# Key loop: the keys' latent by four fp32 products from the context as loaded, the key shift on ScalarE, new orders

**Profile.** The page is one execution under the profiler, slowest core; times in us unless marked ns, Lnnn a source line. Parts: engine busy times, 40 slices in busy tenths (PEclk is TensorE's granted clock), DMA queues, the critical chain, the costliest instruction groups (busy, mean ns, idle before and its releaser), DMA issues. The chain is left out here.

```text
span 1461.5 us, 26236 instructions
## 1 busy us (share of the span) xinstructions
PE 1362.0 (93%) x8368; PEld 1073.4 (73%) x8386; DVE 1011.6 (69%) x2793; ACT 758.8 (52%) x1602; POOL 707.1 (48%) x562
## 2 busy tenths in 40 slices
PE   7899967899999999999999999699999997799997
PEld 6688856788888888888888887577777775344443
DVE  6633326777777777777777774577777775688885
ACT  3444435676666666666767673222222221466664
POOL 1023346777777777777777772122222221244442
PEclk9999978999999999999999999799999998899999
DMA  7525453334344434443434430711111110000000
GB/s 254 168 115 231 187 220 121 123 124 135 125 136 131 137 124 137 127 132 125 140 124 129 131 110 15 284 42 43 43 43 43 43 44 0 1 22 22 22 22 29
DMA packets 95622, 153.62 MB, mean 105 GB/s; under 512 B 9168, under 2 KB 67408, under 8 KB 93520
## 3 DMA queue, kind: packets, MB, share of 16 engines
q1 hardware_dynamic: 95568, 152.92, 30.8%
HBM read 119.33 MB, written 33.55 MB: 105 GB/s over the span
## 5 line engine op out<-in xcount | busy, mean ns | idle before, releaser
L971 PE MATMUL ps<-wvo,yt 128*128 128x512 f32 x768 | 207.6, 407 | 1.6 <-DVE yt L718 1.6
L650 POOL TENSOR_TENSOR pr<-pr,rinv 128x1024 f32<-128x1024 f32 x64 | 121.2, 1894 | 159.7 <-ACT dist L829 150.8
L971 PEld LDWEIGHTS ps<-wvo,yt 128*128 128x128 f32 x768 | 139.2, 188 | 33.4 <-issue 5.0
L1364 PE MATMUL s_ps<-self_wqkv,s_xnt 128*128 128x512 f32 x576 | 145.8, 407 | 1.6 <-ACT s_xnt L1301 1.5
L634 POOL TENSOR_TENSOR cxs<-cx,cxs 128x1028 fp32r<-128x1028 f32 x64 | 140.4, 2194 | 0.9 <-ACT cxs L807 0.8
L820 ACT ACTIVATE pr<-pr,nb 128x256 f32<-128x256 f32 x256 | 127.5, 502 | 7.2 <-DVE nb L738 7.2
L925 PE MATMUL ps<-kvt,qn 128*128 128x256 f32 x768 | 128.8, 291 | 0.0
L1364 PEld LDWEIGHTS s_ps<-self_wqkv,s_xnt 128*128 128x128 f32 x576 | 109.1, 194 | 26.0 <-ACT self_wqkv L1341 1.9
L1140 POOL TENSOR_TENSOR s_pr<-s_pr,s_rinv 128x512 f32<-128x512 f32 x16 | 16.8, 1050 | 212.6 <-DVE s_rinv L1214 212.6
L904 PEld LDWEIGHTS ps<-cxs,wkvc 128*128 128x128 f32 x768 | 102.6, 192 | 17.9 <-POOL cxs L634 12.2
L904 PE MATMUL ps<-cxs,wkvc 128*128 128x258 f32 x768 | 104.5, 286 | 12.0 <-POOL cxs L634 12.0
(11 more groups left out here) (211 smaller groups left out, 3390.3 us busy)
## 6 DMA issues: line engine op xcount, KB each, us to landing
cx<-in_ctxT SPq DMA_DIRECT2D x64, 514.0 KB, 3.9
qn_d<-qn_st SPq DMA_DIRECT2D x8, 2048.0 KB, 6.3
qn_l<-qn_d SPq DMA_DIRECT2D x128, 128.0 KB, 2.1
qr_l<-qr_d SPq DMA_DIRECT2D x128, 128.0 KB, 2.8
wch<-in_Wffn SPq DMA_DIRECT2D x64, 192.0 KB, 2.8
wraw<-in_Wffn SPq DMA_DIRECT2D x16, 768.0 KB, 4.6
qr_d<-ln_buf SPq DMA_DIRECT2D x16, 512.0 KB, 4.8
ln_buf<-in_x SPq DMA_DIRECT2D x16, 256.0 KB, 4.0
```

The lines of the kernel that those rows point to most:

```text
L650: pool.tensor_tensor(pr[:, u], pr[:, u], rinv[:, u, :].rearrange("p (a b) -> p a b", b=1).to_broadcast([P, 4, LM]), ALU.mult).then_inc(pr_ ...
L971: last = pe.matmul(CB, yt[:, ty, b, k, :], wvo[:, a, head(k), :], start=(k + i == 0), stop=(k == H - 1 and i == 2))
L1364: last = pe.matmul(bank, xnt[:, a, c, :], wqkv[:, b, i, c, :], start=(k + c == 0), stop=(k + c == 2 + DC - 1))
```

**Old kernel.**

| | us |
|---|---|
| time, median of 3 runs | 1463.86 (1463.01 to 1466.33) |
| the profiled execution's own time | 1463.38 |
| its span in the trace | 1461.5 |
| TensorE busy | 1362.0 (93% of the span) |
| VectorE busy | 1011.6 (69%) |
| ScalarE busy | 758.8 (52%) |
| GpSimd busy | 707.1 (48%) |

**Computes.**

```python
kv_c = kv @ W_kvc                      # 257 x 512 @ 512 x 128: the keys' latent
q_c = q @ W_dq
k_nope = (kv_c @ W_uk).reshape(b, lk, H, HD)
v = (kv_c @ W_uv).reshape(b, lk, H, HD)
k_rope = _rope(kv_c @ W_kr, lk)
scores = (einsum(q_nope, k_nope) + einsum(q_rope, k_rope)) * scale
scores = where((k_ids <= seg) & (k_ids >= seg - 8), scores, NEG)
out = einsum(softmax(scores), v).reshape(b, lq, H * HD) @ W_o
```

**Change tried.**

- The latent is made by four fp32 products (weights and context as loaded) in place of twelve fp32r products; the copies and subtractions that split the context and these weights are gone, as is the buffer `cxs`. TensorE waits for the context's transfer itself.
- The latent of the next batch is made before the values' product, not after it. The rotary product takes the two parts that need only the latent's high part first.
- The shift of the rotated keys by the last key, a VectorE instruction over 257 columns, becomes a ScalarE activation over 256 columns, with the negated last key as bias.
- VectorE and ScalarE take their work of a step in a new order.

```diff
@@ query_stage, sync
-                sp.dma_start(wkvc_st, Wkvc.rearrange("p c n -> p (c n)")).then_inc(wraw_in, 16)
+                sp.dma_start(wkvc[:], Wkvc).then_inc(wraw_in, 16)
@@ query_stage, vector and scalar
-                dve.tensor_tensor(wkvc[:, 1].rearrange("p c n -> p (c n)"), wkvc_st,
-                                  wkvc[:, 0].rearrange("p c n -> p (c n)").bitcast(F32), ALU.subtract)
...
-                act.copy(wkvc[:, 0].rearrange("p c n -> p (c n)"), wkvc_st)
@@ key_stage, sync
-                            sp.wait_ge(cxl_s, n - 1)
+                            sp.wait_ge(kv_done, n - 1)
@@ key_stage, gpsimd
-                def context_low(m, u):
-                    pool.wait_ge(cxh_s, m + 1)
-                    pool.tensor_tensor(cxs[:, u, 1, :, 0:LK], cx[:, u, :].rearrange("p (c n) -> p c n", c=DC),
-                                       cxs[:, u, 0, :, 0:LK].bitcast(F32), ALU.subtract).then_inc(cxl_s, 1)
@@ key_stage, vector
-                    dve.scalar_tensor_tensor(kp[:, 0:LM], KR[:, 0:LM], KR[:, LM:LK], tk[:, 0:LM], ALU.add, ALU.mult)
-                    dve.tensor_tensor(kp[:, LM:LK], KR[:, LM:LK], tk[:, LM:LK], ALU.mult).then_inc(kp_s, 1)
-                    dve.wait_ge(kp_s, 2 * n + 1)
-                    dve.tensor_scalar(kps[:], kp[:], kp[:, LM:LK], None, ALU.subtract).then_inc(kp_s, 1)
+                    dve.scalar_tensor_tensor(kp[:], KR[:, 0:LM], KR[:, LM:LK], tk[:, 0:LM], ALU.add, ALU.mult)
+                    dve.scalar_tensor_tensor(kp_last[:], KR[:, LM:LK], -1.0, tk[:, LM:LK], ALU.mult, ALU.mult).then_inc(kp_s, 1)
...
+                        latent_keys(n, j)
+                        if one:
+                            total(n - 1, 1 - u)
+                        rotary_keys(n)
                         if three:
                             tile, jb = back_tile(t, j)
                             out_low(n - 3, tile, (s // 4 + (0 if j == 3 else 1)) % 2, jb)
-                        latent_keys(n, j)
-                        rotary_keys(n)
                         if j == 2 and not (isinstance(p, int) and t < 2):
                             residual(t - 2, s // 4, 16 * p)
-                        weight_sum(p, n, s)
-                        if one:
-                            total(n - 1, 1 - u)
+                        if two:
+                            probs_low(n - 2, 0)
                         rotary_keys_low(n)
                         if two:
-                            probs_low(n - 2, 0)
                             probs_low(n - 2, 1)
+                        weight_sum(p, n, s)
                         masked_scores(n, u)
@@ key_stage, scalar
-                def context_high(m, loads, u):
-                    act.wait_ge(cx_in[u], loads)
-                    after(act, kv_done, m - 1)
-                    act.copy(cxs[:, u, 0, :, 0:LK], cx[:, u, :].rearrange("p (c n) -> p c n", c=DC)).then_inc(cxh_s, 1)
...
+                def shifted_keys(n):
+                    act.wait_ge(kp_s, n + 1)
+                    act.activation(kps[:], kp[:], ACT.Identity, bias=kp_last[:, 0:1]).then_inc(kps_s, 1)
...
+                        if one:
+                            exps(n - 1, 1 - u, (s - 1) % 8)
                         if three:
                             out_high(n - 3, t if j == 3 else t - 1, (s // 4 + (0 if j == 3 else 1)) % 2, (j + 1) % 4)
-                        if one:
-                            exps(n - 1, 1 - u, (s - 1) % 8, (0, 1))
                         copy_keys(n, j)
-                        if one:
-                            exps(n - 1, 1 - u, (s - 1) % 8, (2, 3))
+                        shifted_keys(n)
                         if two:
                             copy_probs(n - 2, 0)
                         rotary_keys_high(n)
@@ key_stage, tensor
-                    pe.wait_ge(cxl_s, m + 1)
+                    pe.wait_ge(cx_in[u], loads)
                     after(pe, kvt_s, m)
-                    for i, (a, b) in enumerate(SPLIT):
-                        for c in range(DC):
-                            last = pe.matmul(KV[:, 0:LK + 1], wkvc[:, a, c, :], cxs[:, u, b, c, :],
-                                             start=(i + c == 0), stop=(i == 2 and c == DC - 1))
+                    for c in range(DC):
+                        last = pe.matmul(KV[:, 0:LK], wkvc[:, c, :], cx[:, u, c * LK:(c + 1) * LK],
+                                         start=(c == 0), stop=(c == DC - 1))
...
-                    pe.wait_ge(kvt_s, n + 1)
+                    pe.wait_ge(kvh_s, n + 1)
                     after(pe, krl_s, n)
-                    for i, (a, b) in enumerate(SPLIT):
+                    for i, (a, b) in enumerate(((0, 0), (1, 0), (0, 1))):
+                        if b:
+                            pe.wait_ge(kvt_s, n + 1)
...
-                    pe.wait_ge(kp_s, 2 * n + 2)
-                    pe.matmul(KR[:, 0:LM], fold[:], kps[:, 0:LM], start=True, stop=True).then_inc(fold_s, 1)
+                    pe.wait_ge(kps_s, n + 1)
+                    pe.matmul(KR[:, 0:LM], fold[:], kps[:], start=True, stop=True).then_inc(fold_s, 1)
...
+                        if not (lastp and s == 7):
+                            latent_keys(n + 1, 1 - u, 64 * p + 16 * ((s + 1) // 2) + 16)
                         if two:
                             values(n - 2, (s - 2) % 4)
-                        if not (lastp and s == 7):
-                            latent_keys(n + 1, 1 - u)
```

More of the change, by code:

```diff
@@ L80, in cross_attention @@
     wvo = sb("wvo", [P, 2, H, D], F32R)
-    wkvc = sb("wkvc", [P, 2, DC, KVC], F32R)
+    wkvc = sb("wkvc", [P, DC, KVC])
     wkr = sb("wkr", [P, 2, P], F32R)
@@ L131, in query_stage @@
     wqr0_st, wqr1_st = st_flat[:, 5120:6144], st_flat[:, 6144:7168]
-    wkvc_st, wkr_st = st_flat[:, 7168:7680], st_flat[:, 7680:7808]
+    wkr_st = st_flat[:, 7680:7808]
     wo_st = st_flat.rearrange("p (h n) -> p h n", h=H)
@@ L518, in sem @@
         return ctx.enter_context(nc.semaphore(name))
-    cxs = sb("cxs", [P, 2, 2, DC, LK + 1], F32R)
     kvt = sb("kvt", [P, 2, LK + 1], F32R)
@@ L523, in key_stage @@
     kvr = sb("kvr", [P, 4, 2, KT, KVC], F32R)
-    kp = sb("kp", [P, LK])
-    kps = sb("kps", [P, LK])
+    kp = sb("kp", [P, LM])
+    kp_last = sb("kp_last", [P, 1])
+    kps = sb("kps", [P, LM])
     krot = sb("krot", [P, LM], F32R)
@@ L552, in key_stage @@
     qr_in = [sem("qr_loaded0"), sem("qr_loaded1")]
-    cxh_s, cxl_s = sem("context_high"), sem("context_low")
     qnh_s, qnl_s = sem("queries_high"), sem("queries_low")
@@ L556, in key_stage @@
     kv_done, kvh_s, kvt_s = sem("kv_done"), sem("kvt_high"), sem("kvt_ready")
-    kr_done, kp_s, fold_s = sem("kr_done"), sem("kp_rotated_and_shifted"), sem("kp_folded")
+    kr_done, kp_s, kps_s, fold_s = sem("kr_done"), sem("kp_rotated"), sem("kp_shifted"), sem("kp_folded")
     krh_s, krl_s = sem("rotary_keys_high"), sem("rotary_keys_low")
@@ L665, in pair @@
                             queries_low(n + 1, (s + 1) % 2)
[L666 to L671, removed]
                 queries_low(0, 0)
@@ L674, in _ @@
                 window(0)
-                context_low(1, 1)
                 pair(0)
@@ L787, in _ @@
                 pair(PAIRS - 1)
+                total(B - 1, 1)
                 out_low(B - 3, TILES - 1, 1, 1)
-                total(B - 1, 1)
                 probs_low(B - 2, 0)
@@ L814, in queries_high, with exps @@
                     act.copy(qrt[:, u, :], qr_l[:, u, :]).then_inc(qrh_s, 1)
[L816 to L819, removed]
+                def exps(m, u, s):
+                    act.wait_ge(nb_s, m + 1)
+                    for g in range(4):
                         act.activation(pr[:, u, g, :], pr[:, u, g, :], ACT.Exp, bias=nb[:, u, g:g + 1],
                                        scale=XSCALE, accum_out=rsum[:, u, g:g + 1])
-                    if groups[-1] == 3:
-                        act.activation(e_last[:, u, :], nb[:, u, 0:4], ACT.Exp, bias=smask[:, s:s + 1]).then_inc(exp_s, 1)
+                    act.activation(e_last[:, u, :], nb[:, u, 0:4], ACT.Exp, bias=smask[:, s:s + 1]).then_inc(exp_s, 1)
                 def distance(m, p, s):
@@ L876, in pair @@
                             queries_high(n + 1, loads, (s + 1) % 2)
-                        if not (lastp and s >= 6):
-                            context_high(n + 2, 64 * p + 16 * ((s + 2) // 2) + 16, s % 2)
-                context_high(0, 16, 0)
                 queries_high(0, 16, 0)
                 distance(0, 0, 0)
-                context_high(1, 16, 1)
                 pair(0)
@@ L887, in _ @@
                 pair(PAIRS - 1)
+                exps(B - 1, 1, 7)
                 out_high(B - 3, TILES - 1, 1, 1)
-                exps(B - 1, 1, 7, (0, 1, 2, 3))
                 copy_probs(B - 2, 0)
@@ L898, in _, with latent_keys @@
             def _(pe):
-                def latent_keys(m, u):
-                    pe.wait_ge(cxl_s, m + 1)
+                def latent_keys(m, u, loads):
```

(20 more changed lines are left out.)

**Outcome.** Faster: a run takes 1.6% less time than it did.

The changed kernel takes 1440.82 us (median; 1437.35 to 1443.29) against 1463.43 us before in the same comparison: a ratio of 0.9843, 95% interval 0.9823 to 0.9863, or 22.6 us. That lies in the range that was given, and is nearly twice the 12 us forecast. The profiled execution took 1437.35 us, the quickest of them, so the two traces lie 26.0 us apart (spans 1461.5 and 1435.5 us) and not 22.6.

The account below looks back on a forecast made before the run. TensorE's queue was taken to bound the key loop: fp32 products cost 23 us, removed waits give 32, net 9 gained, plus 3 at the start. 1463.9 - 9 - 3 = 1452 us, range 1440 to 1474.

Parts of the forecast that it names:

- The fp32 products: In each key-loop step, four fp32 latent products in place of twelve fp32r: 0.36 us more per step, 23 us in all.
- the context split is worth little by itself: In the key loop, removing the ScalarE copy and GpSimd subtraction per step gains little, since TensorE's queue is what counts.
- The removed waits: In each step, TensorE's waits for the split latent (0.28 us) and shifted keys (0.34): 0.5 us gained with start and drain, 32 us.
- The fold's wait: TensorE's 0.34 us wait per step for the shifted keys; most of it goes because the shift on ScalarE is shorter.
- the order that did it: In TensorE's queue, values' product between latent and first reader, rotary product starting on the high part: the 0.28 us wait goes.
- The start: At the loop's start, TensorE no longer waits for the first context's split: about 3 us gained.
- The way to slower: In the loop, waits already hidden, or shift queued on ScalarE so the fold waits as before: 1478 us; chance of slower 0.22.

**Why the prediction was right in direction and wrong in size and cause.**

The kernel became 22.6 us faster, 1463.43 to 1440.82 us, where 12 us were forecast: 9 in the loop and 3 at its start.

**The main cause.** VectorE's instructions were being held by GpSimd's subtraction of the context, and the chain that feeds TensorE stood behind them. Before, it was the shift of the rotated keys: 1.38 us beside the subtraction, 0.36 us without it. The four fp32 products read the context as loaded, so that subtraction isn't made. The fp32 products alone, all orders as before, took 1450.4 us; adding back the split as work that nothing reads took 1460.0 us, 9.6 us more. In the new orders the same unread split costs 85 us: 1525.9 against 1440.8 us. There a sum of four elements per partition takes 3.27 us, ends with GpSimd's subtraction, and delays the rotated keys, the shift and the fold; moved behind them, with the split still made, the kernel took 1447.3 us. The second cause is TensorE's order, worth as much: with it undone, the kernel took 1450.7 us, 9.9 us more; whether it needs the other new orders to give that wasn't run. The latent made ahead of the values' product takes the wait for the latent's parts away, 1.2 us in each of the early steps. The remaining 5 us, between the kernel before (1465.1 us in that comparison) and the fp32 products with the unread split (1460.0 us), lie at the start: the first fold product began 3.3 us earlier and the first six steps were 3.0 us shorter, against 2.5 us more in the other 57. The new orders without the fp32 products took 1529.1 us, 4.3% slower than before. So the parts of the change can't be added up: 15 us faster and 63 us slower apart, 23 us faster together.

The Trainium skill, page "SBUF — State Buffer", section "Who interferes with whom", says that VectorE and GpSimd share one pair of SBUF ports under an exclusive lock, which a VectorE instruction needs if it runs in a two-port mode, or if it has two SBUF inputs while the GpSimd instruction reads SBUF. By that rule, the traces agree in which instructions were held: the sum (two SBUF inputs; 3.27 us, and 0.15 when not held) and the shift (SBUF to SBUF; 1.38 and 0.36 us) were; the rotated keys, with one input in PSUM, ran at 0.49 us in the midst of the subtraction. No row names the mode in which the shift ran.

**That the context split is worth little by itself was the step that failed.** It judged GpSimd and ScalarE by busy time, 150.29 and 135.80 us of 200, and took an engine with spare time to be harmless. The runs showed that taking it away was worth 9.6 us in the old orders and 85 us in the new. The row that said otherwise was in the trace before: the shift at 1294 ns in the mean over the whole kernel, while an operation of the same size, the latent's high part read from PSUM, took 489 ns.

```profile
L701 DVE TENSOR_SCALAR kps<-kp 128x257 f32<-128x257 f32 x64 | 82.8, 1294 | 2.3
```

An early step of the same trace shows what it waits for. Here the shift meets only the last 0.47 us of the subtraction (which ends at 241.59), takes 0.62 us, and again ends 0.15 us behind it:

```profile
239.40 2.19 POOL L634 TENSOR_TENSOR cxs<-cx,cxs 128x1028 fp32r<-128x1028 f32 x1
...
241.12 0.62 DVE L701 TENSOR_SCALAR kps<-kp 128x257 f32<-128x257 f32 x1
```

**The steady step: two terms right, the sum a little low.** The fp32 products were put at 0.36 us more and cost 0.28 us. The removed waits were put at 0.5 us and gave 0.47: from the turned probabilities to the fold 1.14 us became 0.87, from the fold to the output product 0.35 became 0.25, and the rotary product's hold of the queue went from 0.46 to 0.36 us. The forecast step gain was 0.14 us over 64 steps, 9 us; measured were 0.21 us and, over the 57 steps after the sixth, 11.6 us. But whose waits they were was wrong. The fold's wait went with the split, not with the shift's move to ScalarE: with TensorE's old order put back, the kernel with the new VectorE and ScalarE orders and the shift took 1450.7 us, the one without them 1450.4 us.

**The first six steps were left out.** They gave 7.3 us (64.3 to 57.0 us). They have little or no output product to fill the queue, so they run at the length of the serial chain, which took 10.35 to 10.43 us in each of the third to sixth steps before and 9.26 to 9.37 after. Sixty-four equal steps were assumed. The prediction had named the order that did it, but for the steady step, where it gives 0.10 us and not 1.1. The other 3.0 us are those of the first two steps, where the granted clock was lower before too (0.79 and 0.73 against 1.00 and 0.83), and stay unexplained in part.

**The start was too small.** 3 us were forecast for the first context's split, and 3.35 us were there. But the latent weights' split in the query stage went too, and a wait of TensorE there fell from 4.56 to 3.28 us. The profiled execution of after also escaped a stretch at a lower granted clock (1.00 against 0.79 from 68 to 76 us): 32 products took 3.71 us there, and 5.09 us in the kernel before.

**The way to slower did not come, for a reason not given.** It had the shift queue behind ScalarE's exponentials and the fold wait as before. In the changed kernel the shift ran on ScalarE at 610.76 and was done at 611.27, before the fold's turn at 611.74. The true danger was VectorE's small sum placed ahead of the rotated keys. It costs nothing in the changed kernel's steady step only because GpSimd is idle soon enough: 1.02 us instead of 3.27.

**What to carry to other kernels.**

Before an engine's work is called free because the engine has spare time, look for instructions of its neighbour that take longer than their size asks and end together with one of its own; a four-element instruction of 3 us is such a mark. Such an instruction here had two inputs in SBUF, or went from SBUF to SBUF; a VectorE reduction over 384 columns of SBUF was not held (0.55 us at 603.57 in the changed kernel, beside GpSimd's 603.48 to 605.38). Put the ones that are held behind the ones that a chain waits for, or where GpSimd is idle: one such move was worth 79 us here. And when a change has parts that touch the same chain, time them apart and together: the fp32 products and the new orders were +15, -63 and together +23 us.

**What the runs showed of the hardware that had not been expected.**

- A held VectorE instruction waits for more than the GpSimd instruction that it meets. The sum that started at 603.05 met one that ended at 604.14, and was passed over for the next, which ran to 606.29; it ended at 606.32. Between two GpSimd instructions that follow at once it found no gap, and that in every step: 18 such sums in 200 us took 3109 ns in the mean.
- Four fp32 products of 257 columns hold TensorE's queue only 0.28 us longer than twelve fp32r products of 258: 1.55 us (604.90 to 606.45, with 0.17 us more in the values' product behind them) against 1.44 us. They run as eight instructions.
- The granted clock in the query stage fell in some executions and not in others with the same work there. From 68 to 76 us it was 0.79 in five of the eight kernels' profiled executions and 1.00 in three, and 32 products took 5.38 us with the fp32 products alone and 3.71 us in the changed kernel. It need not cost anything: in one of the three, the changed kernel with the unread split, the 32 products ahead of them took 5.43 us and not 3.81, and the wait that follows shrank from 3.28 to 1.64 us.
